# A two-FFN and attention kernel: runs of ones ahead of TensorE stages, another order of loads and read backs, and logits folded into the projection

## The edit

- Runs of matmuls with ones (`keep_warm`, 512 bf16 columns each, result unused) stand at five points: 4, 8 and 22 in the first FFN, 26 ahead of attention, 28 ahead of the second FFN.
- The loads of `x` and of transposed `x` are interleaved.
- Of the even experts' sum only batches 0 and 1 are read back early; batches 2 and 3 follow with the odd experts' sum, and GpSimd adds the two before VectorE adds them to `xres`.
- The second FFN's logits are taken as logits of the old residual stream (computed in attention from `tok_t`) plus a part linear in `gated`, as 8 more columns of the projection. The residual is added by TensorE in PSUM through the identity; VectorE reads the statistics from PSUM, and ScalarE copies the result to `xres`. The transposes and logits after the projection are gone.
- The projection's bias is added to `xres` by VectorE at the start of the scan.

```diff
+WIDE = C + EXPERTS
+GROUPS = [(0, 3), (3, 6), (6, 9), (9, 12), (12, 14), (14, 16)]
...
+            load_x(0)
+            load_x(1)
+            load_x_t(0)
+            load_x(2)
+            load_x_t(1)
+            load_x(3)
+            load_x_t(2)
+            load_x_t(3)
...
                 sp.wait_ge(f["acc0"], acc_done(EXPERTS // 2))
-                for b in range(BATCHES):
+                read_back(0, 0)
+                read_back(0, 1)
+
+                sp.wait_ge(f["acc1"], acc_done(EXPERTS // 2))
+                read_back(1, 0)
+                read_back(1, 1)
+                for b in (2, 3):
                     read_back(0, b)
-
-                sp.wait_ge(f["acc1"], acc_done(EXPERTS // 2))
-                for b in range(BATCHES):
                     read_back(1, b)
...
+                for b in (2, 3):
+                    tiles = slice(b * TPB, (b + 1) * TPB)
+                    pool.wait_ge(s_back[0][b], 16 * (k + 1))
+                    pool.wait_ge(s_back[1][b], 16 * (k + 1))
+                    nc.gpsimd.tensor_tensor(acc_sb[:, 1, tiles, :], acc_sb[:, 0, tiles, :], acc_sb[:, 1, tiles, :],
+                                            ALU.add).then_inc(f["summed"], 1)
...
+            def keep_warm(times):
+
+                for n in range(times):
+                    nc.tensor.matmul(bank[1], ones3[:, :],
+                                     ones3[:, :].rearrange("p (a m) -> p a m", a=1).to_broadcast([P, TPB, P]),
+                                     start=True, stop=True)
...
+                    pe.wait_ge(s_mean_of, 2)
+                    keep_warm(4)
                     pe.wait_ge(s_router_n, 1)
...
+                    keep_warm(8)
                     pe.wait_ge(s_router_c, 1)
                     for b in range(BATCHES):
                         logit_tiles(b)
+                    keep_warm(22)
                     pe.wait_ge(s_const, 16 * 3)
-                else:
-                    for half in range(2):
-                        for b in (2 * half, 2 * half + 1):
-                            pe.wait_ge(a_res, b + 1)
-                            if b >= 2:
-                                pe.wait_ge(f["raw_t"], b - 1)
-                            transposes(b, xres, f["raw_ps"])
-                        for b in (2 * half, 2 * half + 1):
-                            logit_tiles(b)
...
             ffn_pe(0)
+            pe.wait_ge(s_back[1][0], 16)
+            keep_warm(26)
...
+            def old_logits(half):
+
+                ps = old_ps[half]
+                pe.wait_ge(a_norm_t, 2 * half + 2)
+                for n in range(TILES // 2):
+                    g = half * TILES // 2 + n
+                    ins = nc.tensor.matmul(ps[:, n * EXPERTS:(n + 1) * EXPERTS],
+                                           tok_t[:, g // TPB, g % TPB * P:(g % TPB + 1) * P], router_c[:, :],
+                                           start=True, stop=True)
+                ins.then_inc(a_old_ps, 1)
...
+            def residual_in(n):
+
+                first, end = GROUPS[n]
+                nc.tensor.matmul(proj_ps(n)[:, :, 0:C], ident, xres[:, first:end, :],
+                                 start=True, stop=False, skip_group_check=True)
+
+            def projected(b):
+                pe.wait_ge(a_gated, b + 1)
+                for t in range(TPB):
+                    g = b * TPB + t
+                    n = next(m for m, (first, end) in enumerate(GROUPS) if first <= g < end)
+                    first, end = GROUPS[n]
+                    ins = nc.tensor.matmul(proj_ps(n)[:, g - first, :], gated[:, b, t * P:(t + 1) * P],
+                                           proj_w_sb[:, :], start=False, stop=g == end - 1, skip_group_check=True)
+                    if g == end - 1:
+                        ins.then_inc(a_proj, 1)
...
+            pe.wait_ge(a_gated, 2)
+            back(3, u - 1, first=True)
             projected(0)
+            residual_in(4)
+            residual_in(5)
             projected(1)
-            back(3, u - 1)
             projected(2)
             projected(3)
+            keep_warm(28)
             ffn_pe(1)
```

More of the change, by code:

```diff
@@ L87, in constant_tables @@
     return f, i
+ONCE = ("root", "centred", "exp", "token_rec", "prob", "prob_et", "odd", "wide_pool",
+        "wide_dve", "prob_ps", "prob_t", "low_ps", "cnt", "cnt_ps", "pcnt", "pcnt_ps",
+        "gates", "gsum_ps", "owner", "token_act")
 class Chain:
@@ L105, in link, with build @@
         self.wait()
-def build(nc, x, x_t, attn_w, attn_b, freq_w, freq_b, out_w, out_b, proj_w, proj_b, identity,
+def build(nc, x, x_t, attn_w, attn_b, freq_w, freq_b, out_w, out_b, proj_w, proj_b, proj_wt, identity,
           router_wt, router_b, blob, fc2_b, const_f, const_i, out):
@@ L208, in build @@
         out_w_sb = sb("out_w_sb", [P, 2, C])
-        proj_w_sb = sb("proj_w_sb", [P, C])
+        proj_w_sb = sb("proj_w_sb", [P, WIDE])
+        proj_wt_sb = sb("proj_wt_sb", [P, C + 1])
+        lin_rb = sb("lin_rb", [P, EXPERTS])
+        lin_bias = sb("lin_bias", [P, EXPERTS])
+        spread = sb("spread", [P, TILES])
+        lin_pre = sb("lin_pre", [P, TILES, EXPERTS])
         ident_col = sb("ident_col", [P, 1])
@@ L237, in build @@
         qv_ps = [(pair[:, 0, :], pair[:, 1, :]), (quad[:, 2, :], quad[:, 3, :])]
+        old_ps = [quad[:, 1, :], bank[1]]
         s_const = sem("s_const")
@@ L263, in build @@
             "normed": "Pool: half of the tiles are normalised",
-            "raw_ps": "PE: a batch of the residual stream transposed, in PSUM",
-            "raw_t": "ACT: the same in tok_t",
             "logit": "PE: a batch's logits in PSUM",
@@ L303, in build @@
             "acc1": "Pool: the same of odd experts",
+            "summed": "Pool: even and odd experts' sums of a batch are added",
             "res": "DVE: a batch of the residual stream is complete",
         }
-        ffn = [{n: sem(f"s{k}_{n}") for n in ffn_signals} for k in range(2)]
+        once = {n: sem(f"s_{n}") for n in ONCE}
+        ffn = [{n: once[n] if n in once else sem(f"s{k}_{n}") for n in ffn_signals} for k in range(2)]
+        s_lin_rb = sem("s_lin_rb")
+        s_lin = sem("s_lin")
+        a_biased = sem("a_biased")
+        a_old_ps = sem("a_old_ps")
+        a_old = sem("a_old")
+        a_read = sem("a_read")
         a_shift = sem("a_shift")
@@ L328, in build, with proj_ps @@
         own_tiles = TILES - SIGN_TILES
+        def proj_ps(n):
+            first, end = GROUPS[n]
+            whole = quad[:, n, :] if n < 4 else pair[:, n - 4, :]
+            return whole[:, 0:(end - first) * WIDE].rearrange("p (t w) -> p t w", w=WIDE)
         def acc_done(experts):
@@ L405, in attention_setup @@
             chain.eng.wait_ge(s_const, 16 * 3)
-            chain.eng.wait_ge(s_wts, 16 * 11)
+            chain.eng.wait_ge(s_wts, 16 * 12)
             g.tensor_copy(q[:, :, 0:PAD], ident_col[:, :].rearrange("p (a b) -> p a b", a=1)
@@ L412, in attention_setup @@
             g.tensor_scalar(freq_col[:, :], freq_col[:, :], PER_TURN, None, ALU.mult).then_inc(s_attn_setup, 1)
+            chain.eng.wait_ge(s_router_c, 1)
+            g.tensor_scalar(lin_rb[:, :], router_c[:, :], proj_wt_sb[:, C:C + 1], float(P), ALU.mult, ALU.mult)\
+                .then_inc(s_lin_rb, 1)
             rest = rows3[:, :, :].rearrange("p a c -> p (a c)")
@@ L453, in wide_and_normed @@
                     ALU.mult).then_inc(f["prob_et"], 1)
-                pool.wait_ge(f["root"], 1)
+                pool.wait_ge(f["root"], k + 1)
+                if k:
+                    pool.wait_ge(a_res, len(GROUPS))
                 for half in range(2):
@@ L513, in ffn_act @@
                 if k:
[L514 to L517, removed]
+                    for n, (first, end) in enumerate(GROUPS):
+                        act.wait_ge(a_read, 1 if n < 4 else 2)
+                        nc.scalar.activation(xres[:, first:end, :], proj_ps(n)[:, :, 0:C], ACT.Copy).then_inc(a_res, 1)
+                act.wait_ge(f["centred"], k + 1)
                 nc.scalar.activation(expd[:, :, :], logits[:, :, :], ACT.Exp).then_inc(f["exp"], 1)
@@ L682, in by_bank @@
                     return a.rearrange("p (h t) e -> p h t e", h=2)
[L684 to L690, removed]
+                dve.wait_ge(f["root"], k + 1)
+                if k == 0:
+                    dve.wait_ge(f["logit"], BATCHES)
+                    link(nc.vector.tensor_tensor(
+                        by_bank(logits[:, :, :]),
+                        pair[:, :, 0:TILES // 2 * EXPERTS].rearrange("p h (t e) -> p h t e", e=EXPERTS),
+                        newton[:, 1, :].rearrange("p (h t a) -> p h t a", h=2, a=1)
+                        .to_broadcast([P, 2, TILES // 2, EXPERTS]), ALU.mult))
+                else:
+                    dve.wait_ge(a_read, 2)
+                    link(nc.vector.tensor_tensor(logits[:, :, :], lin_pre[:, :, :], over_experts(newton[:, 1, :]),
```

(122 more changed lines are left out.)

67 lines of the change are left out of this document (30 added, 37 removed).

## The computation

```python
x = x + 0.5 * ffn(layernorm(x))     # x: 4 x 512 x 128, fp32
x = x + attn(layernorm(x))
x = x + 0.5 * ffn(layernorm(x))

def ffn(x):                         # 2048 tokens, 8 experts, 256 tokens each
    xn = x * rsqrt(mean(x * x) + 1e-5) * norm_weight
    probs = softmax(xn @ router_w.T + router_b)
    gates, idx = top_k(probs.T, 256)
    ye = gelu(xn[idx] @ fc1 + fc1_b) @ fc2 + fc2_b
    out = zeros.at[idx].add(ye * gates)
    return out / max(zeros.at[idx].add(gates), 1e-9)

def attn(x):
    q, v = split(x @ attn_W + attn_b)
    for n in (1, 2, 4, ..., 256):   # a scan over 512 positions
        prev = shift(q, n)          # identity in front
        f = concat(prev, q) @ freq_W + freq_b
        z = concat(sin(f), cos(f)) @ out_W + out_b
        q = z / (max(abs(z)) + 1e-6)
    return (q * v) @ proj_W + proj_b
```

## Baseline

| what | value |
|---|---|
| median of 3 runs | 345.61 us |
| profiled execution, its own time | 346.5 us |
| its span | 344.7 us |
| busy: TensorE, VectorE, ScalarE, GpSimd | 63%, 61%, 44%, 34% |
| DMA, mean | 70 GB/s |
| granted TensorE clock, mean | 0.81 |
| granted clock 8.69 to 15.67 us, as printed | 1.00 |
| granted clock 110 to 117.5 us | 0.50 |
| granted clock 241.5 to 243.5 us | 1.00 |
| granted clock 244.6 to 248.3 us | 0.50 |
| granted clock 251.57 to 255.03 us | 0.55 |

### One profiled run, no edit

How to read it: one execution, slowest core, us unless ns; L and a number is a source line. 1 busy time by engine, 2 the same in 40 slices (tenths; PEclk the granted TensorE clock), 3 DMA queues, 4 the chain that set the end, 5 groups by cost and what they waited for, 6 DMA issues and landing times.

```text
span 344.7 us, 5409 instructions
## 1 busy us (share of the span) xinstructions
PE 217.6 (63%) x1746; PEld 166.8 (48%) x1746; DVE 210.6 (61%) x744; ACT 151.5 (44%) x341; POOL 116.2 (34%) x124
## 2 busy tenths in 40 slices
PE   0840134999500668999999999998740217999100
PEld 0840023899400334666666666666730115999000
DVE  4559773234225954888888888889658781333155
ACT  1035322443300367777777787773246231443000
POOL 2289707778840000000000000000087027778810
PEclk9995555899955599999999999999665555999755
DMA  7883952213463000000000000000003002223367
GB/s 188 277 370 128 343 208 52 58 51 36 36 146 122 0 1 2 2 0 2 2 2 0 2 2 2 0 2 2 1 0 130 0 9 57 59 46 35 36 156 224
DMA packets 14934, 24.02 MB, mean 70 GB/s; under 512 B 3008, under 2 KB 8896, under 8 KB 14400
## 3 DMA queue, kind: packets, MB, share of 16 engines
q1 hardware_dynamic: 9600, 15.20, 13.4%
q0 software_dynamic: 5312, 8.52, 11.4%
HBM read 14.15 MB, written 9.57 MB: 69 GB/s over the span
## 4 chain that ended last, share of the span: by engine, by line
PE 50%; DVE 23%; DMA 9%; POOL 7%; issue 6%; ACT 3%; SPq 1%; POOLq 1%; DVEq 0%
PE quad L1087 7%; POOL acc L481 7%; PE quad L1134 6%; PE bank L1190 6%; PE quad L1173 5%; PE pair L1173 5%; PE pair L1101 5%; DVE compared L725 5%; PE quad L1137 4%; DMA acc<-y_gated,token_i 4%; PE pair L1001 4%; DVE xres L856 3%; PE quad L1034 2%; DMA acc_sb<-acc 2%; DMA tok_t<-in_x_t 2%
## 5 line engine op out<-in xcount | busy, mean ns | idle before, releaser
L445 POOL COPY prob_wide<-normed 128x512 f32<-128x512 f32 x2 | 1.3, 662 | 154.4 <-DVE normed L701 154.4
L481 POOL DMA_INDIRECT acc<-y_gated,token_i x32 | 45.2, 1414 | 9.8 <-issue 9.1
L558 ACT ACTIVATE hidden<-quad,weights 128x256 f32<-128x256 f32 x64 | 26.9, 471 | 42.8 <-PE quad L1087 42.5
L469 POOL DMA_INDIRECT taken<-rows,token_i x32 | 30.5, 954 | 36.9 <-DVE token_i L816 27.7
L1087 PE MATMUL quad<-taken_t,weights 128*128 128x256 f32 x128 | 35.1, 422 | 1.6 <-DVE taken_t L827 1.3
L856 DVE SCALAR_TENSOR_TENSOR xres<-acc_sb,gate_sum,xres 128x128 f32<-128x128 f32 x64 | 17.9, 347 | 26.1 <-DMA acc_sb<-acc 25.7
L1101 PEld LDWEIGHTS pair<-weights,hidden 128*128 128x128 f32 x256 | 30.8, 192 | 0.7
L1101 PE MATMUL pair<-weights,hidden 128*128 128x128 f32 x256 | 30.8, 275 | 0.0
L835 DVE TENSOR_TENSOR y_sum<-pair,fc_bias 128x256 f32<-128x256 f32 x16 | 6.8, 425 | 38.0 <-PE pair L1101 38.0
L1087 PEld LDWEIGHTS quad<-taken_t,weights 128*128 128x128 f32 x128 | 25.8, 213 | 6.6 <-DVE taken_t L827 3.2
L911 DVE SCALAR_TENSOR_TENSOR frac<-turns,phase 128x256 f32<-128x256 f32 x36 | 15.3, 425 | 17.6 <-ACT turns L574 17.2
(11 more groups left out here) (169 smaller groups left out, 441.5 us busy)
## 6 DMA issues: line engine op xcount, KB each, us to landing
weights<-in_blob SPq DMA_DIRECT2D x8, 514.0 KB, 8.5
acc<-acc_sb POOLq DMA_DIRECT2D x4, 1024.0 KB, 7.5
acc_sb<-acc SPq DMA_DIRECT2D x16, 256.0 KB, 4.2
rows<-normed SPq DMA_DIRECT2D x4, 544.0 KB, 2.7
xres<-in_x SPq DMA_DIRECT2D x4, 256.0 KB, 4.1
tok_t<-in_x_t SPq DMA_DIRECT2D x4, 256.0 KB, 6.1
out<-xres SPq DMA_DIRECT2D x4, 256.0 KB, 2.3
fc_bias<-in_fc_b SPq DMA_DIRECT2D x1, 512.0 KB, 5.4
```

The costliest lines, as they stand in the source:

```text
L469: nc.gpsimd.indirect_dma_start(out=taken[:, e, c, :], out_offset=None, in_=rows_dram[k], in_offset=bass.IndirectOffsetOnAxis(ap=token_i[:, ...
L481: nc.gpsimd.indirect_dma_start(out=acc_dram[k][e % 2], out_offset=bass.IndirectOffsetOnAxis(ap=token_i[:, n:n + 1], axis=0), in_=y_gated[: ...
L558: ins = nc.scalar.activation(hidden[:, e % 2, ft, :], quad[:, 2 * (e % 2) + half, t * CAP:(t + 1) * CAP], ACT.Gelu, bias=weights[:, e, FF ...
```

## A guess before measuring

The prediction took the program as one chain through router, attention and second FFN, so shortening a stage's chain shortens the kernel. 345.6 - 4 - 2.5 - 5.7 = 333.4, called 334 us, range 329.5 to 338.5.

## Timing with the edit

New time over old: 0.9864, so faster.

The changed kernel takes 341.66 us (4 runs, 340.69 to 342.78) beside 346.0 us (4 runs): 4.3 us less by the medians, 4.7 by the ratio of 0.9864 (95% interval 0.9815 to 0.9914). The forecast of 334 us (329.5 to 338.5) was 7.7 us too low. The profiled execution's span fell from 344.7 to 340.0 us.

| stage (ends at) | before, us | after, us | difference |
|---|---|---|---|
| start to the first FFN's transposes (their end) | 22.73 | 22.98 | +0.25 |
| to the issue of the last scatter | 74.95 | 74.60 | -0.35 |
| to the scan's first z matmuls | 36.02 | 34.73 | -1.29 |
| scan, to the z_max read at its end | 96.47 | 96.36 | -0.11 |
| to the end of the second FFN's transposes | 24.86 | 19.53 | -5.33 |

The account below looks back on a forecast made before the run.

Parts of the forecast that it names:

- 5.7 for this stage: Into the second FFN: both logits runs go with transposes and copies around them, 4 us; remaining transposes run warm, 1.7 us.
- Statistics and root: Into the second FFN: until now hidden beside the logits, they become the end; no separate size given.
- First FFN: Ones ahead halve logits and transposes, about 3 and 1.7 us; 22 ones behind the logits may cost 0.5: 4 us gained.
- Into attention: GpSimd takes 2.11 us of additions off VectorE, last scatter lands about 1.5 sooner, about 1 us lost: 2.5 gained.
- The shorter landing of the last scatter: Ahead of attention: halving the early read back should shorten the last scatter's 6.23 us landing by about 1.5.
- Old logits and bias: Where the scan starts: this added work costs about 1 us.
- The end: Program's end: scatter lands 1.5 us earlier, but half of the sums' data is read later and passes GpSimd: zero.
- The other side: Clock stays low: batches of 22 and 28 ones delay stages 5 and 6 us, warm transposes' 3.4 lost: 348 us; slower 0.02.

## Review

### Why the prediction was wrong

The direction was right and the size was not: 12 us of gain were forecast; 4.3 were timed by the medians, 4.7 by the ratio, and 4.7 lie between the two profiled spans.

**The main cause of what was measured** is the fold of the second FFN's logits into the projection, with TensorE kept at its upper clock behind it. From the scan's end to the end of the second FFN's transposes the kernel takes 19.53 us in place of 24.86. With the fold alone, no ones and all else as before, that stretch took 21.04 us and the kernel 344.4 beside 347.34 us. So 3.8 of the 5.3 us are the fold, and 1.5 the warm transposes (1.98 us against 3.49). The forecast had 5.7 for this stage. Statistics and root, hidden beside the logits before, do become what this stage waits for, as it said. The fold also has a price elsewhere (2.2 us ahead of the scan, below): alone, it shortened the whole kernel by 2.5 to 2.9 us of the 4.3 to 4.7.

**First FFN: 4 us forecast, none measured.** This is the step that failed most, 3.9 of the 7.5 us. The forecast took it that ones ahead of the logits would keep them at the upper clock (warm), that they would end 3 us earlier, and that the 22 ones behind them would cost 0.5 us. It failed in each of the three. The logits of the first two batches did run warm (16 records in 2.22 us), but then TensorE waited for the next transposed x until 11.48 us, and the granted clock was 0.50 again from 11 us; the last 16 records took 3.58 us. The logits ended at 15.07 us, 0.6 earlier. In two other profiled kernels with the same start most of the first 16 records ran cold as well (3.36 us in one). The 22 ones began at the low clock and took 6.15 us, not the 4.8 of warm ones. The probabilities' last copy was ready at 18.90 us and the transposes behind the ones started at 21.22: 2.3 us of delay, more than the 1.9 us that warm transposes save (1.76 against 3.62). Taking the 22 ones out left the ratio where it was (0.9860 against 0.9864); with 12 in their place the kernel took 339.54 us.

**Into attention: 2.5 us forecast, 1.3 measured.** The shorter landing of the last scatter came as forecast (6.23 to 4.59 us). Two terms on the other side were too small. Old logits and bias ahead of the scan were put at 1 us; with the fold alone this stretch took 2.2 us longer than before (38.2 against 36.0). And nothing was put down for what GpSimd's sums cost VectorE: four additions took 3.17 us in place of 1.15 while GpSimd summed. The Trainium skill's page "SBUF — State Buffer", section "Who interferes with whom", says that "A DVE instruction with two SBUF inputs contends with a GpSimd instruction that reads SBUF". The trace agrees, with those 3.17 us: both inputs of these additions lie in SBUF. It hangs on when the two meet: in the profiles of the kernels with no ones, or 12, in place of the 22, whose code is the same here, the sums started only as the additions ended or behind them. The additions took 1.15 us there and the stretch 33.2 and 33.3 us, 2.7 to 2.9 less than before.

The sums are still worth having here: with VectorE making all additions the kernel took 341.75 us, and 338.51 with the first FFN's sums kept (neither had sums on GpSimd at the end). Without them VectorE had 2.1 us of additions more ahead of the second half, TensorE sat idle for 3.5 us and met its next work at granted clock 0.50.

**The end: zero forecast, 2.1 us lost.** The last scatter took 2.2 us less to land, more than the 1.5 forecast. Behind it 4.3 us were given back. Of these 2.4 come from reading half of one sum later: with these additions on VectorE and the later read kept, the way from the first late read back to the last addition was as long (10.67 us against 10.47, and 8.03 before); with the early read back put in again it was 7.8. The other 1.9 come from something the forecast didn't have. GpSimd's drain at the program's end started only with its second sum, ran 7.1 us and outlasted the last store by 1.8. With the second FFN's additions on VectorE instead, nothing else changed, the engine that stores waited 0.2 us there in place of 2.0, the stretch from the late read back to the end fell from 15.06 to 13.3 us, and the kernel took 338.51 us.

The forecast's terms summed to 12.2 us of gain and the spans differ by 4.7. The four misses, 3.9, 1.2, 0.4 and 2.1 us, make up that difference of 7.5, less 0.1 us that the scan itself gained.

**The other side, that ones delay the real work** by 5 and 6 us at the batches of 22 and 28, was right in kind for the 22, with 2.3 us, and not for the 28. Those ran in the shadow of statistics and softmax: the transposes behind them started 0.04 us after their operand was ready.

What stays open: with the second FFN's additions on VectorE the timed gain over the changed kernel is 3.3 us, and the end of its trace explains 1.7. With 12 ones in place of the 22 it is about 2.5, and the trace shows 0.8 that belongs to them. The 4, 8 and 26 ones and the order of the loads were not taken out one by one, so what each is worth is not shown.

### What to carry to other kernels

Ones that hold the clock stand in TensorE's queue ahead of the real work: count them at the cold rate and so that they end before that work's operand is ready (even 12 cold ones, 5.13 us, held the transposes up for 1.3 us here), and check that no wait for a load follows before the warm work comes. Work moved to GpSimd is not free because GpSimd was idle: look at which two-input VectorE operations it will overlap, and at the program's end, whether GpSimd's own drain then becomes the last thing to finish. A gain that lets an engine wait less can also save its clock: taking 2.1 us of additions off VectorE ahead of the scan shortened the kernel by 3.2 us.

### What the runs showed of the hardware that was not expected

- The clock printed for the program's first microseconds is not to be trusted here. The profile of the changed kernel prints 1.00 from 3.3 to 6.9 us, where 8 ones took 3.57 us (0.45 each), while from 17.6 us on, at a printed 0.98, they took about 0.22. The Trainium skill's page "TensorE: Matmul & The Clock Gate", section "What's actually happening", says that "the default state is throttled, and activity releases the throttle". The durations agree with that, the printed value does not.
- GpSimd's drain at the program's end finished about 5.6 us after its last sum ended (334.1 to 339.7), and the program waited for it. In the kernels with no ones, or 12, in place of the 22 it was 5.7.
- A one-column VectorE operation of the threshold search (two inputs in SBUF) had a mean of 386 ns in one execution and 192 in another, while GpSimd was at work. Two of the long ones started just after a GpSimd instruction and ended with it (one took 0.80 us, to 32.5, beside a copy of 1.03 us that ended there). Over seven rounds that is 1.4 us, about as much as warm transposes give.
